# The second attention score of a graph layer: from a product with a repeated weight column to quarter-tile matmuls on a column already computed

## The chip, the cores and the metric

One core of a Trainium2 chip runs the whole network. The metric is device time in microseconds (us), the median of the runs of a kernel. Engines are named as in the profile: PE is the matmul engine (TensorE), PEld its weight loads, DVE the vector engine, ACT the scalar engine, POOL GpSimd, SP the engine that issues most DMAs.

## What is computed

x has 128 graphs of 64 nodes with 256 features; `adj` is one 64 x 64 adjacency with a full diagonal, shared by all. Four layers follow each other, each of the form x = x + layer(relu(layernorm(x))). Layers 0 and 1 are multi-head attentions, layer 3 a gated recurrence of three steps. The change is in layer 2, the graph attention:

```python
h = einsum('bnc,cf->bnf', x, W)
s1 = einsum('bnf,f->bn', h, a1); s2 = einsum('bnf,f->bn', h, a2)
e = leaky_relu(s1[:, :, None] + s2[:, None, :], 0.2) * mask
h_prime = einsum('bij,bjf->bif', softmax(e, axis=2), h)
return elu(h_prime + beta * h)
```

So s1 is needed once per row i, and s2 has to stand along the row: every row i of a graph needs the same 64 values s2[j].

## The kernel before

**Tiles.** The 8192 rows are 64 tiles of 128 rows, two graphs to a tile: partitions 0 to 63 are one graph, 64 to 127 the other. Four tiles make a chunk (`CT` = 4), and there are 16 chunks. A product in near-fp32 accuracy is written by `product` (L91 to L101): each operand is split into a high and a low part (`Parts`), and three matmuls per 128 rows of depth add up hi x hi, lo x hi and hi x lo. With a depth of 256 a `product` is 6 matmuls. All of them carry the line L99 in the profile. Plain fp32 matmuls and transposes carry their own lines.

**The graph layer of one chunk.** PE transposes the normalised rows into `g_hT`; ACT and DVE split them. `graph_product` multiplies each of the four tiles by `g_w`, which is W with two more columns, W a1 and W a2, so each tile yields 258 columns: 256 of h, then s1, then s2. Tiles 0 and 2 go to one PSUM bank (`bank`), tiles 1 and 3 to the next; `copy_hw` on ACT (L782) brings each to `hw` in SBUF and counts `hw_copied`, and a bank's second tile waits for the copy of its first. `graph_s2` (L1479) then builds s2 along the rows in another way: a stationary `wa2`, the column W a2 repeated 128 times, times the moving `g_hT` of all four tiles. That is one `product` with 512 columns, written to the first of the two banks, and it waits for the third copy, which frees that bank. `graph_scores` on DVE (L1119) adds to it column `D` of `hw` (s1), then leaky relu, mask and row maximum; POOL subtracts the maximum, ACT takes the exponential, DVE normalises to `att`, PE transposes it (L1486) and multiplies it by `hw` (L1494).

**Where it stands.** Chunks 0 and 1 pass the graph layer at the end of layer 1, in a stretch written out by hand (L1612 to L1642), in which the score banks called `high` serve as PSUM. The other 14 chunks pass it inside the recurrence: `halves` runs groups of two chunks, a group is six halves (three steps for two chunks in turn), and `half(s)` has, on each engine, the recurrence's work for one step of one chunk, with pieces of the graph layer of a later chunk put between. Halves 1 and 3 of a group carry `graph_a`. PE's order in them is: transposes (L1512), u3 products, `graph_rows`, adjacency aggregation (L1553, 64 fp32 matmuls of 64 x 64 x 64, one in each quarter of the array in turn), u5 products, `graph_product` 0 and 1, w4 products, `graph_product` 2 and 3, w3 products, `graph_s2`, w5 products. A group of weight products (u3, u5, w3, w4, w5) is 12 matmuls of 512 columns. ACT's order is: ..., copies 0 and 1 of `hw`, two copies of h (L854), two tanh of r (L859), copies 2 and 3 of `hw`. DVE's is: ..., update of h, r sums (L1225), z sums (L1236), `graph_scores`. The next half begins on DVE with the r product (L1196) and the low part of it (L1198), for which the u5 products wait.

**Other lines.** `wa2` is made once, in the iteration after the first of layer 1: its high part on ACT (L735), its low part on DVE (L1040). The profile names that tile `wa`.

Of the kernel before, what the change touches and what calls it, by code (L numbers as in the profile page):

```python
# [7 lines left out]
ALU = mybir.AluOpType  # L8
ACT = mybir.ActivationFunctionType
AX = mybir.AxisListType  # L10

B, N, D = 128, 64, 256
HEADS = 8
HD = D // HEADS
P = 128
# [3 lines left out]
CT = 4  # L19
# [8 lines left out]
def wait(eng, sem, count):  # L28

    if not isinstance(count, int) or count > 0:  # L30
        eng.wait_ge(sem, count)
# [28 lines left out]
def f32(ap):  # L60
    return ap.bitcast(F32)
# [56 lines left out]
def network(nc, x, ident, psum, layers, a, out):  # L118
# [9 lines left out]
    with Phase(nc) as ctx:  # L128
# [57 lines left out]
        wT["u5"] = Parts(plan, "u5T", [P, FT, D], start["stage"])  # L186
        wa_terms = sb("wa_terms", [P, FT, 2 * D], F32, start["stage"] + 4096)
        g_w = Parts(plan, "g_w", [P, FT, WX], start["stage"] + 4096)
        wa2 = Parts(plan, "wa2", [P, FT, P], start["stage"] + 8256)
        u_stage = w_stage[:, 0, :, :]  # L190
        y_neg = w_stage[:, 0, :, :].rearrange("p o (c d) -> p (o c) d", d=D)
        tok = w_stage[:, 1, :, :].rearrange("p o (c d) -> p (o c) d", d=D)
# [263 lines left out]
        with nc.Block() as block:  # L456
# [184 lines left out]
            def _(act):  # L641
# [70 lines left out]
                def body(i, par, lay):  # L712
                    if exists(i - 1):
                        copy_pT(i)
                    if exists(i + 1):
                        split_high(i + 1)
                    o_normalise(i, par, lay)
                    if exists(i):
                        for r in range(R - 1):
                            exponential(i, par, r)  # L720
                    if exists(i - 1):
                        o_high(i - 1)
                    if exists(i):
                        exponential(i, par, R - 1)
                    if isinstance(i, int):
                        if i == CHUNKS - 1:
                            weight_high(0)
                            weight_high(1)
                            act.wait_ge(wa_steps, 2)
                            act.activation(g_w.hi[:], w_ext[:], ACT.Copy).then_inc(gw_hi_ready, 1)  # L730
                        if i == CHUNKS:
                            weight_high(2)
                        if i == CHUNKS + 1:
                            act.wait_ge(x_biased, CHUNKS)
                            act.activation(wa2.hi[:], w_ext[:, :, D + 1:D + 2].to_broadcast([P, FT, P]), ACT.Copy)\  # L735
                                .then_inc(gw_hi_ready, 1)
                        if i == CHUNKS + 2:
                            weight_high(3)
                            weight_high(4)
                    if isinstance(i, int) and i == -1:  # L740
                        act.wait_ge(small_loaded, 16 * len(small))
                    if exists(i + 1):
                        copy_projection(i + 1, 0, qT, lay)
                    if exists(i + 2):
                        normalise(i, par, lay)
                    if exists(i + 1):
                        copy_projection(i + 1, 1, kT, lay)
                        copy_v(i + 1, 1 - par)
                    if isinstance(i, int) and i == -1:
                        act.wait_ge(w_loaded[3], 16)  # L750
                        act.activation(parts[0]["o"].hi[:], stage[:, 3, :, :], ACT.Copy).then_inc(w_hi_ready, 1)
                        act.activation(bv_rows[:], col_bias[:, 2, :].unsqueeze(2).to_broadcast([P, FT, P]), ACT.Copy)\
                            .then_inc(bv_spread, 1)
                    if isinstance(i, int) and i == CHUNKS - 3:
                        act.wait_ge(w1_loaded, 16 * len(names))
                        for n in range(len(names)):
                            act.activation(parts[1][names[n]].hi[:], stage[:, n, :, :], ACT.Copy)\
                                .then_inc(w_hi_ready, 1)
# [20 lines left out]

                def copy_hw(c, t, psum=ring, bank=2, dst=hw):  # L780
                    act.wait_ge(hw_ready, c * CT + t + 1)
                    act.activation(dst[:, t, :], psum[:, bank + t % 2, 0:WX], ACT.Copy).then_inc(hw_copied, 1)  # L782

                def g_exponential(c):
                    act.wait_ge(e_shifted, c + 1)
# [122 lines left out]
            def _(dve):  # L908
# [101 lines left out]
                def later_weights(i):  # L1010
                    if i == CHUNKS - 2:
                        dve.wait_ge(w_added_loaded, 16 * 3)
                        dve.tensor_tensor(w_stage[:, :, :, 0:D], w_stage[:, :, :, 0:D], w_stage[:, :, :, D:2 * D], ALU.add)\
                            .then_inc(halves_added, 1)
                        dve.wait_ge(later_loaded, 16 * 4)
                        for n in range(2):
                            last = dve.tensor_tensor(wa_terms[:, :, n * D:(n + 1) * D], w_ext[:, :, 0:D],
                                                     a_rows[:, n, :].unsqueeze(1).to_broadcast([P, FT, D]), ALU.mult)
                        last.then_inc(wa_steps, 1)
                        dve.wait_ge(wa_steps, 1)  # L1020
                        for n in range(2):
                            last = dve.reduce_sum(w_ext[:, :, D + n], wa_terms[:, :, n * D:(n + 1) * D], AX.X)
                        last.then_inc(wa_steps, 1)
                    if i == CHUNKS - 1:
                        weight_low(0)
                        weight_low(1)
                        dve.wait_ge(gw_hi_ready, 1)
                        dve.tensor_tensor(g_w.lo[:], w_ext[:], f32(g_w.hi[:]), ALU.subtract).then_inc(gw_lo_ready, 1)
                    if i == CHUNKS:
                        weight_low(2)  # L1030
                        dve.wait_ge(b_loaded, 16 * 5)
                        for n, (wb, ub) in enumerate(((0, 3), (1, 3), (2, 4))):
                            dve.tensor_tensor(bias[:, n, :], b_stage[:, wb, :], b_stage[:, ub, :], ALU.add)\
                                .then_inc(b_ready, 1)
                        dve.wait_ge(b_ready, 3)
                        for n in range(2):
                            dve.tensor_scalar(bias_half[:, n, :], bias[:, n, :], 0.5, None, ALU.mult).then_inc(b_ready, 1)
                    if i == CHUNKS + 1:
                        dve.wait_ge(gw_hi_ready, 2)
                        dve.tensor_tensor(wa2.lo[:], w_ext[:, :, D + 1:D + 2].to_broadcast([P, FT, P]), f32(wa2.hi[:]),  # L1040
                                          ALU.subtract).then_inc(gw_lo_ready, 1)
                    if i == CHUNKS + 2:
                        weight_low(3)
                        weight_low(4)
# [73 lines left out]

                def graph_scores(c, psum=ring, bank=2, src=hw):  # L1119
                    dve.wait_ge(s2_ready, c + 1)  # L1120
                    dve.wait_ge(hw_copied, (c + 1) * CT)
                    for g in range(2):
                        rows = slice(g * N, (g + 1) * N)
                        s2 = psum[rows, bank, :].rearrange("p (t g j) -> p t g j", g=2, j=N)[:, :, g, :]
                        last = dve.tensor_tensor(e[rows, :, :], s2,
                                                 src[rows, :, D:D + 1].to_broadcast([N, CT, N]), ALU.add)
                    last.then_inc(e_sum, 1)
# [168 lines left out]
            def _(pe):  # L1296
# [164 lines left out]
                def moving(parts_):  # L1461
                    return [pair(parts_, slice(None), k, slice(None)) for k in range(FT)]
# [13 lines left out]
                    stat = [pair(g_hT, slice(None), k, slice(t * P, (t + 1) * P)) for k in range(FT)]  # L1476
                    product(pe, psum[:, bank + t % 2, 0:WX], stat, moving(g_w)).then_inc(hw_ready, 1)

                def graph_s2(c, psum=ring, bank=2):  # L1479
                    pe.wait_ge(hw_copied, c * CT + 3)  # L1480
                    product(pe, psum[:, bank, :], moving(wa2), moving(g_hT)).then_inc(s2_ready, 1)

                def graph_attT(c, psum=ring, bank=2):
                    pe.wait_ge(att_ready, c + 1)
# [17 lines left out]
                def half(s):  # L1502
# [74 lines left out]
                        for m in range(FT):  # L1577
                            product(pe, ring[:, m, :], columns(wT["w4"], m), moving(agg)).then_inc(r_ready, 1)
                    if s.graph_a is not None:
                        for t in (2, 3):  # L1580
                            pe.wait_ge(hw_copied, s.graph_a * CT + t - 1)
                            graph_product(s.graph_a, t)
                    if s.graph_b is not None:
                        graph_aggregate(s.graph_b)
                    if not s.last:
# [30 lines left out]
                graph_rows(0, high)  # L1616
                values(T - 1, 1)
                pe.wait_ge(g_hT_lo_ready, FT)
                pe.wait_ge(gw_lo_ready, 2)
                pe.wait_ge(s_masked, T * R)  # L1620
                for t in range(CT):
                    wait(pe, hw_copied, t - 1)
                    graph_product(0, t, high, 2)
                graph_s2(0, high, 2)
                p_transposes(T, 0)
# [3 lines left out]
                graph_attT(0, high, 2)  # L1629
                pe.wait_ge(g_hT_lo_ready, 2 * FT)  # L1630
                for t in range(CT):
                    if t >= 2:
                        pe.wait_ge(hw_copied, CT + t - 1)
                    graph_product(1, t, high, 0)
                graph_s2(1, high, 0)
                graph_aggregate(0, high, 2)
                o_products(T + 1, 1)
                graph_attT(1, high, 0)
# [62 lines left out]
```

## Time and profile before

| what | value |
|---|---|
| median of 3 runs | 1570.43 us (1569.55 to 1574.69) |
| profiled execution: its time, its span | 1572.46 us, 1570.4 us |
| PE busy | 1483.0 us, 94% of the span |
| DVE busy | 1243.8 us, 79% |
| ACT busy | 993.3 us, 63% |
| POOL busy | 534.6 us, 34% |
| chain that ended last, PE's share | 69% |

The profile is of one execution. Its span runs from the first to the last instruction; its time has 2.06 us more around the span. Busy shares are means over stages with different limits, so they tell less than the rows of a single stage.

### The profile page before, as it was taken

How to read it: one execution, taken by the hardware profiler on the slowest of the kernel's cores; microseconds unless marked ns; L12 is line 12 of the kernel's file. 1: busy time of each engine (PE TensorE's matmuls, PEld its weight loads, DVE VectorE, ACT ScalarE, POOL GpSimd, SP SyncE). 2: the span in 40 equal slices, each digit the busy share in tenths (PEclk: the TensorE clock that was granted, in tenths of full speed). 3: DMA queues.
4: the chain of work that ended last, by engine and by line, in shares of the span. 5: the costliest groups of instructions: out<-in, count | busy, mean ns of one | idle time of the engine just before them, and what ended most of it. 6: DMA issues, size and time to landing. Idle time of an engine off the chain costs nothing.

```text
span 1570.4 us, 45103 instructions
## 1 busy us (share of the span) xinstructions
PE 1483.0 (94%) x18552; PEld 1259.4 (80%) x18552; DVE 1243.8 (79%) x2511; ACT 993.3 (63%) x1793; POOL 534.6 (34%) x622
## 2 busy tenths in 40 slices
PE   3899999899999997699999999999999999999997
PEld 3789989799888886488788788788788788787885
DVE  3787887988899997588788788788788788888766
ACT  3676767667777775566666666666666566666553
POOL 1667767667788885311111111111101111111000
PEclk9999999999999999799999999999999999999999
DMA  9200000002233224100000000000000000000000
GB/s 255 84 3 0 0 0 1 16 16 43 56 59 74 53 55 56 28 1 1 28 1 1 29 1 1 29 1 1 28 1 1 28 1 1 28 2 1 28 2 27
DMA packets 36805, 40.86 MB, mean 26 GB/s; under 512 B 11840, under 2 KB 31808, under 8 KB 36672
## 3 DMA queue, kind: packets, MB, share of 16 engines
q0 software_dynamic: 4608, 16.78, 5.7%
q1 hardware_dynamic: 32064, 22.10, 5.0%
q8 instruction: 109, 1.79, 0.5%
q14 instruction: 24, 0.20, 0.0%
HBM read 13.71 MB, written 8.39 MB: 14 GB/s over the span
## 4 chain that ended last, share of the span: by engine, by line
PE 69%; DVE 16%; issue 5%; POOL 5%; ACT 4%; DMA 1%; SPq 0%; DVEq 0%; POOLq 0%; ACTq 0%
PE ring L99 32%; PE scores L99 22%; PE scores L1553 3%; PE ring L1347 2%; PE scores L1311 2%; DVE total L957 2%; POOL s L530 2%; PE ring L1512 2%; PE ring L1494 2%; PE ring L1384 1%; DVE hv L1186 1%; DVE hv L1184 1%; PE ring L1602 1%; DVE r L1225 1%; PE ring L1467 1%
## 5 line engine op out<-in xcount | busy, mean ns | idle before, releaser
L530 POOL TENSOR_TENSOR s<-s,mx 128x512 f32<-128x512 f32 x128 | 138.4, 1110 | 48.1 <-DVE mx L953 48.0
L536 POOL TENSOR_TENSOR s<-s,rtotal 128x512 f32<-128x512 f32 x128 | 131.5, 1058 | 36.4 <-DVE rtotal L959 36.2
L594 POOL TENSOR_TENSOR r_var_eps<-r_mean_var,eps 128x4 f32<-128x4 f32 x16 | 8.2, 510 | 371.1 <-DVE r_mean_var L1107 371.1
L669 ACT ACTIVATE s<-s 128x512 f32<-128x512 f32 x128 | 78.4, 642 | 77.6 <-POOL s L530 77.6
L1198 DVE TENSOR_TENSOR rhp_lo<-r,rhp_hi 128x1024 fp32r<-128x1024 f32 x48 | 58.8, 1226 | 70.6 <-ACT rhp_hi L816 70.6
L948 DVE SCALAR_TENSOR_TENSOR s<-scores,mask 128x512 f32<-128x512 f32 x128 | 87.0, 680 | 35.0 <-PE scores L1311 35.0
L808 ACT ACTIVATE later_w<-ring 128x512 f32<-128x512 f32 x64 | 34.8, 596 | 114.2 <-PE ring L1512 114.2
L841 ACT ACTIVATE hv<-scores,bias 128x512 f32<-128x512 f32 x96 | 66.2, 690 | 57.1 <-PE scores L99 57.1
L1206 DVE TENSOR_TENSOR agg_lo<-scores,agg_hi 128x512 fp32r<-128x512 f32 x96 | 61.8, 685 | 50.1 <-ACT agg_hi L835 49.6
L681 ACT ACTIVATE pT<-ring 128x512 f32<-128x512 f32 x128 | 66.1, 603 | 46.9 <-PE ring L1347 46.9
L859 ACT ACTIVATE r<-r,bias_half 128x512 f32<-128x512 f32 x96 | 64.3, 716 | 44.7 <-DVE r L1225 44.7
L953 DVE TENSOR_REDUCE mx<-s 128x8 f32<-128x512 f32 x128 | 87.9, 686 | 4.4
L99 PE MATMUL scores<-rhp_hi,u5T_hi 128*128 128x512 f32 x192 | 81.0, 422 | 1.8 <-DVE rhp_lo L1198 1.8
L957 DVE TENSOR_REDUCE total<-s 128x8 f32<-128x512 f32 x128 | 82.5, 645 | 0.0
L594 POOL TENSOR_TENSOR g_var_eps<-g_mean_var,eps 128x4 f32<-128x4 f32 x16 | 7.3, 458 | 211.4 <-DVE g_mean_var L1107 211.4
L99 PE MATMUL ring<-agg_hi,w4T_hi 128*128 128x512 f32 x192 | 78.7, 410 | 0.0
L99 PE MATMUL scores<-agg_hi,w3T_hi 128*128 128x512 f32 x192 | 78.3, 408 | 0.0
L99 PE MATMUL scores<-agg_hi,w5T_hi 128*128 128x512 f32 x192 | 77.0, 401 | 0.0
L99 PE MATMUL ring<-agg_lo,w4T_hi 128*128 128x512 f32 x192 | 76.0, 396 | 0.0
L99 PE MATMUL ring<-agg_hi,w4T_lo 128*128 128x512 f32 x192 | 76.0, 396 | 0.0
L99 PE MATMUL scores<-rhp_lo,u5T_hi 128*128 128x512 f32 x192 | 75.9, 396 | 0.0
L99 PE MATMUL scores<-agg_hi,w5T_lo 128*128 128x512 f32 x192 | 75.8, 395 | 0.0
(295 smaller groups left out, 5170.3 us busy)
## 6 DMA issues: line engine op xcount, KB each, us to landing
x<-beta_less_one POOLq DMA_DIRECT2D x16, 512.0 KB, 4.6
x<-o POOLq DMA_DIRECT2D x16, 512.0 KB, 6.5
out_x<-x SPq DMA_DIRECT2D x16, 512.0 KB, 2.9
x<-in_x SPq DMA_DIRECT2D x1, 6656.0 KB, 30.4
later_w<-in_L_gnn_w_w SPq DMA_DIRECT2D x3, 512.0 KB, 6.8
x<-in_x SPq DMA_DIRECT2D x1, 1024.0 KB, 10.4
stage<-in_L_gnn_w_qkv SPq DMA_DIRECT2D x3, 256.0 KB, 3.1
x<-in_x SPq DMA_DIRECT2D x1, 512.0 KB, 4.0
```

The source lines that it names most:

```text
L99: last = pe.matmul(out, s, m, start=(begins and n == 0), stop=(ends and n == len(terms) - 1))
L530: pool.tensor_tensor(sr, sr, mx[:, r, :].unsqueeze(2).to_broadcast([P, CT * 2, N]), ALU.subtract).then_inc(s_shifted, 1)
L536: pool.tensor_tensor(sr, sr, rtotal[:, r, :].unsqueeze(2).to_broadcast([P, CT * 2, N]), ALU.mult).then_inc(p_ready, 1)
L669: act.activation(s[:, par, r, :, :, :], s[:, par, r, :, :, :], ACT.Exp).then_inc(p_exp, 1)
L681: act.activation(pT[:, r, :, :].rearrange("p t q -> p (t q)"), ring[:, r, :], ACT.Copy).then_inc(pT_copied, 1)
L841: act.activation(hv[:, m, :], high[:, 2 + m, :], ACT.Tanh, bias=bias[:, 2, m:m + 1])\
L859: act.activation(r[:, m, :], r[:, m, :], ACT.Tanh, bias=bias_half[:, 1, m:m + 1], scale=0.5)\
L948: dve.scalar_tensor_tensor(sr(par, r), scores[:, r, :].rearrange("p (a k) -> p a k", k=N), SCALE, masks[layer_of(i, lay)][:].unsqueeze(1). ...
L953: dve.reduce_max(mx[:, r, :], sr(par, r), AX.X).then_inc(s_max, 1)
L957: dve.reduce_sum(total[:, r, :], sr(par, r), AX.X).then_inc(p_total, 1)
L1198: dve.tensor_tensor(rhp.lo[:], r[:], f32(rhp.hi[:]), ALU.subtract).then_inc(rh_lo_ready, 1)
L1206: dve.tensor_tensor(agg.lo[:].rearrange("p m (t g q) -> p g m t q", t=CT, g=2)[:, g], high[:, g, :].rearrange("p (m t q) -> p m t q", m=FT ...
```

## The change

`graph_s2` no longer multiplies `wa2` by `g_hT`. It takes s2 from the last column of `hw`, where `graph_product` has put it already as a column (one value per node, on the partitions). For each tile and each graph g of the tile, the 64 values `hw[own, t, D+1]` repeated 64 times are the stationary, and a 64 x 64 block of the identity is the moving operand; the result has s2[j] in column j of every one of 64 rows. These are 8 plain fp32 matmuls of 64 x 64 x 64 per chunk, in two quarters of the array by turns (rows and columns 0 to 63 for g = 0, 64 to 127 for g = 1). The first graphs' results go to the first bank, the second graphs' to the next bank, so both banks must be free and all four copies done. `copy_hw` counts once per two tiles, so tile 2 now waits for copies 0 and 1 together. `wa2` and the two instructions that made it are gone.

```diff
-        wa2 = Parts(plan, "wa2", [P, FT, P], start["stage"] + 8256)
...
-                        if i == CHUNKS + 1:
-                            act.wait_ge(x_biased, CHUNKS)
-                            act.activation(wa2.hi[:], w_ext[:, :, D + 1:D + 2].to_broadcast([P, FT, P]), ACT.Copy)\
-                                .then_inc(gw_hi_ready, 1)
...
-                    act.activation(dst[:, t, :], psum[:, bank + t % 2, 0:WX], ACT.Copy).then_inc(hw_copied, 1)
+                    done = act.activation(dst[:, t, :], psum[:, bank + t % 2, 0:WX], ACT.Copy)
+                    if t % 2 == 1:
+                        done.then_inc(hw_copied, 1)
...
-                    if i == CHUNKS + 1:
-                        dve.wait_ge(gw_hi_ready, 2)
-                        dve.tensor_tensor(wa2.lo[:], w_ext[:, :, D + 1:D + 2].to_broadcast([P, FT, P]), f32(wa2.hi[:]),
-                                          ALU.subtract).then_inc(gw_lo_ready, 1)
...
-                    dve.wait_ge(hw_copied, (c + 1) * CT)
+                    dve.wait_ge(hw_copied, (c + 1) * FT)
...
-                        s2 = psum[rows, bank, :].rearrange("p (t g j) -> p t g j", g=2, j=N)[:, :, g, :]
+                        s2 = psum[rows, bank + g, 0:CT * N].rearrange("p (t j) -> p t j", j=N)
...
-                def graph_s2(c, psum=ring, bank=2):
-                    pe.wait_ge(hw_copied, c * CT + 3)
-                    product(pe, psum[:, bank, :], moving(wa2), moving(g_hT)).then_inc(s2_ready, 1)
+                def graph_s2(c, psum=ring, bank=2, src=hw):
+                    wait_apart(pe, hw_copied, (c + 1) * FT)
+                    for t in range(CT):
+                        for g in range(2):
+                            own = slice(g * N, (g + 1) * N)
+                            last = pe.matmul(psum[own, bank + g, t * N:(t + 1) * N],
+                                             src[own, t, D + 1:D + 2].to_broadcast([N, N]), ident[own, own],
+                                             start=True, stop=True)
+                    last.then_inc(s2_ready, 1)
...
-                        for t in (2, 3):
-                            pe.wait_ge(hw_copied, s.graph_a * CT + t - 1)
-                            graph_product(s.graph_a, t)
+                        pe.wait_ge(hw_copied, s.graph_a * FT + 1)
+                        graph_product(s.graph_a, 2)
+                        graph_product(s.graph_a, 3)
...
-                    wait(pe, hw_copied, t - 1)
+                    wait(pe, hw_copied, t // 2)
                     graph_product(0, t, high, 2)
...
-                    if t >= 2:
-                        pe.wait_ge(hw_copied, CT + t - 1)
+                    pe.wait_ge(hw_copied, FT + t // 2)
                     graph_product(1, t, high, 0)
-                graph_s2(1, high, 0)
+                graph_s2(1, high, 0, hw_next)
```

## Rows read from the trace of the kernel before

**Rows 1.** Busy time by stretch: one group of six halves; granted clock behind POOL.
```profile
core 0: us, PE busy (x) PEld busy (x) DVE busy (x) ACT busy (x) POOL busy (x), PEclk, DMA share, GB/s
1013.06:1128.63 115.57, 113.75 (x908) 93.30 (x909) 92.41 (x166) 72.20 (x127) 12.86 (x18) 1.00 0.03 10
```

**Rows 2.** Chain that ended last, in order of time, in one group: start, us, what.
```profile
1016.99 1.09 PE scores L1553 x64
1018.08 2.99 PE scores L99 x12
...
1026.73 2.79 PE scores L99 x12
1029.52 1.39 PE ring L99 x6
...
1033.69 0.87 PE ring L1512 x8
...
1044.64 1.73 PE ring L1494 x8
...
1069.04 1.39 PE ring L99 x6
```

**Rows 3.** Groups of PE by form, and the instructions of L1553 (ns min/median/max).
```profile
L99 PE MATMUL ring<-g_hT_hi,wa_hi 128*128 128x512 f32 x28 | 11.0, 392 | 0.0
...
L1553 PE MATMUL scores<-adjT,later_w x2048: 218/218/267, 690.1 to 1542.0; 64*64 64x64 f32 x187
```

**Rows 4.** Timeline of ACT in halves 1 and 3: copies of hw.
```profile
1022.54 0.39 ACT L782 ACTIVATE hw<-ring 128x258 f32<-128x258 f32 x1 [0.32 <-PE ring L99]
...
1027.76 0.64 ACT L782 ACTIVATE hw<-ring 128x258 f32<-128x258 f32 x2
...
1067.49 0.64 ACT L782 ACTIVATE hw<-ring 128x258 f32<-128x258 f32 x2
```

**Rows 5.** Timeline of PE in halves 1 and 2: third tile's product, u5 products.
```profile
1025.13 0.28 PE L99 MATMUL ring<-g_w_hi,g_hT_hi 128*128 128x258 f32 x1
...
1038.34 0.50 PE L99 MATMUL scores<-rhp_hi,u5T_hi 128*128 128x512 f32 x1
```

**Rows 6.** Timeline of DVE in halves 1 and 2, idle time before in brackets.
```profile
1030.94 0.86 DVE L1125 TENSOR_TENSOR e<-ring,hw 64x256 f32<-64x256 f32 x2 [0.70 <-PE ring L99]
...
1033.09 1.22 DVE L1196 SCALAR_TENSOR_TENSOR r<-r,h_b 128x1024 f32<-128x1024 f32 x1
1036.23 1.23 DVE L1198 TENSOR_TENSOR rhp_lo<-r,rhp_hi 128x1024 fp32r<-128x1024 f32 x1 [1.93 <-ACT rhp_hi L816]
```

**Rows 7.** Timelines of PE and ACT around chunks 0 and 1, ahead of the recurrence.
```profile
602.88 0.42 PE L99 MATMUL scores<-g_w_hi,g_hT_hi 128*128 128x258 f32 x1
...
603.12 0.39 ACT L782 ACTIVATE hw<-scores 128x258 f32<-128x258 f32 x1 [0.90 <-PE scores L99]
...
604.98 0.39 ACT L782 ACTIVATE hw<-scores 128x258 f32<-128x258 f32 x1 [0.33 <-PE scores L99]
...
606.20 0.27 PE L1347 MATMUL ring<-ident,s 128*128 128x128 f32 x1
...
616.96 0.31 PE L99 MATMUL scores<-g_w_hi,g_hT_hi 128*128 128x258 f32 x1
...
617.15 0.39 ACT L782 ACTIVATE hw_next<-scores 128x258 f32<-128x258 f32 x1 [0.33 <-PE scores L99]
...
618.63 0.39 ACT L782 ACTIVATE hw_next<-scores 128x258 f32<-128x258 f32 x1 [0.33 <-PE scores L99]
...
619.86 1.89 PE L1494 MATMUL scores<-hw,attT 128*128 128x256 f32 x8
```

**Rows 8.** Making of wa2 (timelines of ACT, DVE) and the chain there.
```profile
347.00 0.40 ACT L735 ACTIVATE wa_hi<-w_ext 128x256 fp32r<-128x256 f32 x1
...
350.21 1.13 DVE L1040 TENSOR_TENSOR wa_lo<-w_ext,wa_hi 128x256 fp32r<-128x256 f32 x1
...
344.58 8.52 PE ring L99 x48
```

More of the change, by code:

```diff
@@ L1618, in _ @@
                 pe.wait_ge(g_hT_lo_ready, FT)
-                pe.wait_ge(gw_lo_ready, 2)
+                pe.wait_ge(gw_lo_ready, 1)
                 pe.wait_ge(s_masked, T * R)
                 for t in range(CT):
-                    wait(pe, hw_copied, t - 1)
+                    wait(pe, hw_copied, t // 2)
                     graph_product(0, t, high, 2)
```

## The prediction, as it was made before the result was known

> **What bounds the kernel now.** I read the busy time by stretch first. In a group of six halves PE is busy 113.75 of 115.57 us at a granted clock of 1.00, the full level of 2.4 GHz; DVE has 92.41, ACT 72.20 [rows 1]. So in the recurrence PE's own instructions are the time, and a matmul less there is time less unless a wait takes its place. The chain of waits says the same, instruction by instruction: in the stretch shown it never leaves PE, and `graph_s2` stands on it with its full 1.39 us, between the w3 and the w5 products [rows 2]. The groups by form give the count: each of the six matmuls of `graph_s2` appears 14 times over the recurrence (one group of two is 28), a mean of 392 ns from start to end, overlapping its neighbours [rows 3]; on the chain six take 1.39 us, 0.232 each [rows 2]. Then I read the timelines of ACT, DVE and PE around `graph_s2`, for what the new waits can hold up.
>
> **The change part by part.**
>
> *Removed on PE.* Six matmuls of 512 columns per chunk: 1.39 us on the chain [rows 2], 14 times in the recurrence, twice ahead of it.
>
> *Added on PE.* Eight fp32 matmuls of 64 x 64 x 64 per chunk. The trace has the same shape and type in L1553: 64 of them take 1.09 us of the chain, 17 ns each, but these go round all four quarters of the array [rows 2], so each quarter is used again after 68 ns. The new ones go round two quarters. What sets the 17 ns isn't shown. If it is the rate at which matmuls start, eight take 0.14 us. If it is the time a quarter is taken, two quarters give one matmul per 34 ns, and eight take 0.27 us. If neighbours in different quarters don't overlap at all, they take 8 x 68 = 0.55 us. The nearest row without quarters is L1512, eight fp32 transposes over the whole array in 0.87 us, 109 ns each [rows 2]: eight like that make 0.87 us. I take 0.27: it is the reading in which the row's own turn of four quarters carries over with nothing added. To that comes the change between whole array and quarters. The 12 products behind L1553 take 2.99 us, the same 12 behind other products 2.79 [rows 2]: 0.20 us per passage. Sum 0.47 us; bounds 0.14 (no cost of changing) and 1.07 (0.87 + 0.20). Saved per chunk: 1.39 - 0.47 = 0.92 us; bounds 1.25 and 0.32. Times 14: 12.9 us; bounds 17.5 and 4.5.
>
> On fp32 the trace and a page can be weighed. L1494, fp32 of 256 columns, takes 1.73 us for eight, 0.216 each, where the split products take 0.232 for 512 [rows 2]: 1.9 times per column, weight load included. The Trainium skill, "FP8 and Floating Point Precision", section "TensorE Precision Notes", has true fp32 as four passes through the array. By that rule a 64-column matmul is an estimated 4 x 64/512 x 0.232 = 0.116 us, and eight in two quarters 0.46 us; with the 0.20 the saving would be 0.73 us a chunk, 10.2 us in 14. The row of the same shape decides against it here, since four quarters at 0.116 each would start one per 29 ns, and L1553 starts one per 17.
>
> On the start of small matmuls a second page speaks against the change. The Trainium skill, "TensorE: Matmul & The Clock Gate", section "Back-to-back issue gap", puts matmuls of 1 to 64 columns at about 25 ns apart, or about 62 ns where the sequencer's microcode handles each. By 62 ns eight would be an estimated 0.50 us and the saving 0.69 a chunk; by 25 ns nothing of the 34 changes. The 17 ns of L1553 lie under both.
>
> *The repeated column as stationary.* It reads one element 64 times per partition. No row shows a weight load of that kind; L1553's stationary reads 64 neighbours. I take the same cost; the bounds above hold it.
>
> *The wait on all four copies.* Before, `graph_s2` needed the third copy, now it needs the fourth. In half 1 copies 2 and 3 run from 1027.76 for 0.64, so end at 1028.40 [rows 4], and `graph_s2` starts on the chain at 1029.52 [rows 2]: 1.1 us to spare. In half 3 they end at 1068.13 [rows 4], 0.9 before it starts at 1069.04 [rows 2]. Nothing ahead of `graph_s2` is changed, so this stays hidden. Behind the wait stand the w5 products and the next half; each microsecond by which the copies came later than now, beyond that slack, would be a microsecond of PE.
>
> *Tile 2's wait on copies 0 and 1.* Copy 1 ends at 1022.93 [rows 4], tile 2's product starts at 1025.13 [rows 5]: hidden by the w4 products, which are 2.8 us.
>
> *What comes sooner, and what is late next.* DVE sat idle 0.70 us for s2 before its two adds at 1030.94 [rows 6]; PE's s2 would be there 0.92 sooner, so DVE starts 0.70 sooner and its queue sets it. The adds keep 64 x 256 elements each, so 0.86 us. Then follow the r product and its low part, which ended at 1037.46 [rows 6], while PE's u5 products start at 1038.34 [rows 5]: 0.88 us to spare. If that chain didn't move at all, PE would come 0.92 sooner and wait 0.04. It does move: DVE waits 1.93 us there for ACT [rows 6], which waits for PE's transposes. So the saving passes through.
>
> *Chunks 0 and 1.* Here the coarser counts are not hidden. Chunk 0: tile 2's product started at 602.88, copy 1 ended at 603.51, so it starts 0.6 later; copy 3 ended at 605.37, so then about 605.97, and the new `graph_s2` ends some 0.47 behind, about 606.45, where PE had gone on at 606.20 [rows 7]: 0.25 lost. Chunk 1: tile 2's product at 616.96 against copy 1's end at 617.54, 0.6 late; copy 3 ends at 619.02 + 0.6, `graph_s2` about 620.1, where PE had gone on at 619.86 [rows 7]: 0.25 lost. Together +0.5 us; bounds 0 and 1.0.
>
> *wa2's making.* 0.40 us of ACT and 1.13 us of DVE [rows 8], once, while the chain is 8.52 us of PE products from 344.58 to 353.10 [rows 8], which end after both. Nothing gained; 1.1 us if the chain went through DVE there.
>
> **The sum.** -12.9 + 0.5 = -12.4 us, from 1572.46, the profiled execution's time (span 1570.4 and 2.06 around it), to 1560.1. That execution is 2.03 above the median of the runs, so against 1570.43 I forecast 1558.0, 0.79% faster.
>
> **Rivals.**
>
> *A: the quarters don't overlap, or the repeated column loads slowly.* Each matmul at the whole array's 109 ns: saving 0.32 x 14 = 4.5, less 0.5 to 1.0, so about 1567. At the 68 ns of a quarter it would be 0.64 x 14 - 0.5 = 8.5, 1562, which I count to the forecast. For it: two quarters by turns appear nowhere in the trace. Against it: the 17 ns of L1553.
>
> *B: the saving is turned into a wait.* The place is the wait on the fourth copy in halves 1 and 3. The copies would have to end about 1.8 to 2.0 us later, relative to PE, than they do. Or a wait I don't see in the next half takes the 0.92. Either gives 1570. Against it: the chain never leaves PE here, and the slacks are 0.9 to 1.1 and 0.88.
>
> *C: slower.* A single matmul of this shape takes 218 ns from start to end [rows 3]. If each of the eight had to end before the next, as when one quarter's load waits for the other's result, they would be 1.74, with the change 1.94 us, 0.55 more than now, 7.7 us over 14 chunks: 1578. It decides from 0.15 us a matmul on, (1.39 - 0.20) / 8. Against it: in L1553 and the transposes the next starts long before the last ends; for it: only that a repeated element as stationary isn't in the trace.
>
> **How the numbers follow.** Forecast 0.75, A 0.09, B 0.08, C 0.08. The forecast's own range is 1553 (17.5 saved, nothing lost: 1552.9) to 1563. The range to give takes in A: 1553 to 1567, which leaves out most of B and C, 0.16. About 0.3%, 4.7 us, is what a measurement can tell from no change, so 1565.7 is the edge: faster is the forecast and the better part of A's spread, 0.78; within 0.3% the rest of A and B, 0.14; slower C, 0.08.
>
> **What would show it.** A group of six halves takes 115.57 - 1.84 = 113.7 us, at a clock of 1.00. The new matmuls' eight stand on the chain with about 0.3 us, and the w5 products behind them with 2.99 in place of 2.79. DVE's wait before the adds in halves 1 and 3 is gone; ACT's copies 2 and 3 end before PE comes to `graph_s2`. The stretch from 600 to 620 is longer by about half a microsecond. Wrong it would be if `graph_s2` took over 0.6 us, if PE showed an idle time before it, or if u5 waited for DVE.

## The result, and the profile after

| what | before | changed |
|---|---|---|
| median | 1572.54 us (14 runs) | 1564.51 us (14 runs) |
| ratio of changed to before | | 0.9952, 95% interval 0.9941 to 0.9962 |
| profiled execution: time, span | 1572.46, 1570.4 us | 1564.52, 1562.8 us |

The change saves 7.5 us, 6.0 to 9.3 by the interval. The forecast was 12.4 us. The time lies inside the stated range of 1553 to 1567, but above the forecast's own part of it, which ended at 1563. The forecast counted from the 1570.43 of three runs, and 14 runs of the kernel before have 1572.54; by the time saved, 7.5 us stand at the very edge of that part (1570.43 - 1563 = 7.4). A second comparison gave 0.9957 (0.9939 to 0.9975).

The chain that ended last, in order of time, in half 1 of the same group as in [rows 2], for the changed kernel (start, us, what):

```profile
1022.97 2.79 PE scores L99 x12
1025.76 0.61 PE ring L1477 x16
1026.37 2.99 PE scores L99 x12
1029.35 0.88 PE ring L1511 x8
```

Where six matmuls stood with 1.39 us there is now 0.61, and the w5 products behind them take 2.99 in place of 2.79: together 0.81, so 0.58 saved, not 0.92. The count is what to look at: x16, for eight matmuls in the code. All records of the line in the recurrence (ns min/median/max):

```profile
L1477 PE MATMUL ring<-ident,hw x224: 217/218/267, 682.1 to 1408.5; 64*64 64x64 f32 x112
```

224 over 14 chunks is 16 a chunk. The busy time of the group that answers to [rows 1]:

```profile
core 0: us, PE busy (x) PEld busy (x) DVE busy (x) ACT busy (x) POOL busy (x), PEclk, DMA share, GB/s
1009.30:1124.03 114.73, 112.62 (x928) 92.03 (x929) 92.35 (x166) 72.02 (x126) 12.85 (x18) 1.00 0.03 10
```

PE has 20 records more (928 for 908, ten per second score) and is busy 1.13 us less, at the same full clock. The group is 0.84 us shorter, where the forecast had 1.84: two second scores give 1.16, and PE stands 0.49 us in place of 0.19 at the return of the loop that ends the group.

The timelines of ACT, PEld and PE in half 1, which answer to [rows 4]:

```profile
1024.00 0.64 ACT L777 ACTIVATE hw<-ring 128x258 f32<-128x258 f32 x2
...
1025.68 0.54 PEld L1477 LDWEIGHTS ring<-ident,hw 64*64 64x64 f32 x16 [0.36 <-issue]
1025.68 0.68 PE L1477 MATMUL ring<-ident,hw 64*64 64x64 f32 x16
```

The last copy ends at 1024.64, about a microsecond before PE needs it, so the new wait is hidden. DVE, which answers to [rows 6]:

```profile
1026.51 0.86 DVE L1118 TENSOR_TENSOR e<-ring,hw 64x256 f32<-64x256 f32 x2
...
1031.89 1.22 DVE L1191 TENSOR_TENSOR rhp_lo<-r,rhp_hi 128x1024 fp32r<-128x1024 f32 x1 [2.02 <-ACT rhp_hi L813]
```

Its wait of 0.70 us before the adds is gone, as forecast.

Ahead of the recurrence the copies now stand on the chain (chunks 0 and 1, against [rows 7]):

```profile
601.35 0.40 ACT hw L777
...
603.53 0.39 ACT hw L777
...
603.97 0.68 PE scores L1477 x16
...
615.59 0.39 ACT hw_next L777
...
617.77 0.39 ACT hw_next L777
...
618.21 0.68 PE scores L1477 x16
```

**Where the 7.7 us of the two spans come from.** In the recurrence 14 x 0.58 = 8.1 less. From the first graph product (600.14 before, 598.36 after) to the end of PE's long wait at the recurrence's start, 54.71 us became 55.20: 0.5 lost. The w4 products stand close behind that wait, in which PE is idle for 8.9 us before and 9.8 after, and start at the lower level of the clock: the granted clock was 0.50 from 654.85 to 658.40 in the kernel before and from 653.56 to 659.40 in the changed one, and 1.00 and 0.99 behind. The chain has them so in the kernel before:

```profile
656.82 3.78 PE ring L99 x12
660.60 5.60 PE scores L99 x24
```

and in the changed kernel:

```profile
655.53 4.86 PE ring L99 x12
660.39 5.60 PE scores L99 x24
```

That is 1.1 lost, but this piece moved between 3.72 and 4.93 us over the profiles of this study, 3.72 in a second profile of the changed kernel. The stretch before the first graph product was 1.8 shorter; that point lay between 598.4 and 605.3 over all profiles. About 0.7 went elsewhere, 0.4 of it at the four returns of the loop (from the start of the w5 products that end an iteration to the next u3 products: 3.24 to 3.87 us before, 3.30 to 3.80 after). So only the 8.1 and part of the 0.5 are the edit's.

### The profile page after: what moved, and what is told of

Its sections match the earlier page's. It is cut to its first block, busy times and chain, and to the rows that moved or that the text cites. A ratio compares the mean times of both kernels' runs of the same rounds, so it can differ in the third digit from the quotient of the medians.

```text
span 1562.8 us, 45412 instructions
## 1 busy us (share of the span) xinstructions
PE 1475.4 (94%) x18712; PEld 1250.7 (80%) x18712; DVE 1242.6 (80%) x2510; ACT 992.2 (63%) x1792; POOL 533.9 (34%) x622
## 4 chain that ended last, share of the span: by engine, by line
PE 68%; DVE 15%; issue 5%; POOL 5%; ACT 4%; DMA 1%; SPq 0%; DVEq 0%; POOLq 0%; ACTq 0%
PE ring L99 31%; PE scores L99 22%; PE scores L1552 3%; PE ring L1340 2%; PE scores L1304 2%; DVE total L954 2%; POOL s L529 2%; PE ring L1511 2%; PE ring L1493 2%; PE ring L1377 1%; DVE hv L1179 1%; DVE hv L1177 1%; PE ring L1601 1%; DVE r L1218 1%; POOL rstd L520 1%
## 5 line engine op out<-in xcount | busy, mean ns | idle before, releaser
L99 PE MATMUL scores<-agg_lo,w5T_hi 128*128 128x512 f32 x192 | 75.9, 395 | 0.0
```

The costliest lines, as they stand in the source:

```text
L99: last = pe.matmul(out, s, m, start=(begins and n == 0), stop=(ends and n == len(terms) - 1))
```

## The experiments

My theory after the result: a plain fp32 matmul is two instructions on PE, so the term of the sum has twice the count. Rivals: a repeated column loads slowly; the passage between whole array and quarters costs more than 0.20; each start takes 38 ns whatever the quarter.

**Whole-array transposes.** Four transposes spread the column over all 128 rows, in the layout of the kernel before.

```diff
-                        s2 = psum[rows, bank + g, 0:CT * N].rearrange("p (t j) -> p t j", j=N)
+                        s2 = psum[rows, bank, :].rearrange("p (t g j) -> p t g j", g=2, j=N)[:, :, g, :]
...
-                        for g in range(2):
-                            own = slice(g * N, (g + 1) * N)
-                            last = pe.matmul(psum[own, bank + g, t * N:(t + 1) * N],
-                                             src[own, t, D + 1:D + 2].to_broadcast([N, N]), ident[own, own],
-                                             start=True, stop=True)
+                        last = pe.transpose(psum[:, bank, t * P:(t + 1) * P],
+                                            src[:, t, D + 1:D + 2].to_broadcast([P, P]), ident[:])
```

> Second score by four whole-array transposes of the repeated column, in place of eight quarter matmuls; the layout and bank of the kernel before. My theory (sixteen instructions): a plain fp32 matmul is two instructions on PE, a transpose one, so four instructions at 0.10 to 0.11 us and no passage between whole array and quarters: 0.44 us per chunk against 0.81 in the changed kernel and 1.39 before. Saving 0.95 x 14 = 13.3, less 0.5 ahead of the recurrence: 12.8 us, ratio to the kernel before 0.992. Rival (the repeated column loads slowly): each transpose takes 0.15 us or more, 0.6 per chunk and up, ratio 0.995 or above.

Ratio 0.9936 (0.9916 to 0.9956). The chain in half 1:

```profile
1028.36 0.44 PE ring L1475 x4
1028.79 2.80 PE scores L99 x12
```

Four records, 0.109 us each, the time of a transpose of ordinary rows in [rows 2], and nothing added to the w5 products. So the repeated column costs nothing extra here. The ratio is about 10 us saved, where 12.8 were expected; its interval takes 12.8 in.

**Whole-array matmuls.** The same with `pe.matmul` in place of `pe.transpose`.

> Second score by four plain fp32 matmuls over the whole array. My theory: eight instructions of 128 columns at about 0.11 us, 0.87 per chunk, no passage: about what the quarters cost with theirs, saving 0.52 x 14 - 0.5 = 6.8 us, ratio 0.9957. Rival (the passage and not the number of instructions is what I sized too small): eight instructions as eight cheap starts, 0.3 us per chunk, ratio 0.991.

Ratio 0.9986 (0.9968 to 1.0004). The chain:

```profile
1031.67 0.89 PE ring L1475 x8
1032.56 2.81 PE scores L99 x12
```

Eight records for four matmuls, 0.111 each: the very step from one instruction to two, with the operands unchanged. The row is as expected, and the rival with cheap starts falls. The total came out smaller than the row: 0.48 x 14 = 6.7 were saved in the recurrence's second scores, but this profile has 2.3 us more from the first graph product to chunk 1's adds (22.25 for 19.92) and again a slow piece (4.93) at the recurrence's start.

**One quarter at a time.**

```diff
-                    for t in range(CT):
-                        for g in range(2):
+                    for g in range(2):
+                        for t in range(CT):
```

> The eight quarter matmuls in another order: four tiles in one quarter, then four in the other. My theory: a quarter is taken some 70 to 76 ns by each of the two instructions of a matmul, and two quarters by turns give one start per 38 ns; in a row sixteen take 1.1 to 1.2 us, with the passage 1.4, so nothing is left of the gain: ratio 0.999 to 1.001. Rival (38 ns is what any such instruction takes to start): no change from the changed kernel, 0.995.

Ratio 0.9986 (0.9970 to 1.0003). The chain:

```profile
1031.09 0.89 PE ring L1477 x16
1031.98 2.99 PE scores L99 x12
```

Neither number was right: 0.89 lies between 0.61 and the 1.1 to 1.2 expected. The start times of the records tell why. Behind the first two of a quarter they stand about 58 ns from one to the next within that quarter, and the second quarter's first record starts (1031.305) before the last three of the first have started (the last at 1031.47). So the two overlap for a part of the time even in this order. In the changed kernel the starts come in pairs 5 to 8 ns apart, one in each quarter, a pair every 58 ns; in L1553 in bursts of four, 7 ns apart, a burst every 59 ns. So an instruction takes its quarter for 58 ns, not for the 68 I had read off, and quarters run beside each other.

**Neighbouring columns as stationary**, wrong data for the second score:

```diff
-                                             src[own, t, D + 1:D + 2].to_broadcast([N, N]), ident[own, own],
+                                             src[own, t, 0:N], ident[own, own],
```

> The stationary is 64 neighbouring columns of hw and not one column repeated (so the second score is wrong data). My theory: the chain shows the sixteen instructions with 0.61 us as in the changed kernel. Rival (a repeated column loads slowly): they fall toward 16 x 17 ns, 0.27 us.

```profile
1026.30 0.61 PE ring L1477 x16
```

The same 0.61; the repeated column is out.

**Half the tiles**, so half the matmuls (`for t in range(FT)` in `graph_s2`); the other two tiles get no second score.

> Only the first two of the four tiles get their second score (the other two add what is left in the bank), so four quarter matmuls in place of eight. If a matmul is two instructions of 58 ns to its quarter, the chain shows eight instructions with 0.61 - 4 x 58 = 0.38 us, which is near the 0.27 that the prediction gave to eight; if the cost were mostly paid once, it stays near 0.5.

```profile
1027.61 0.38 PE ring L1477 x8
```

0.38, as expected.

**The matmuls twice** (`for t in list(range(CT)) * 2`).

> The eight quarter matmuls are issued twice (the second time over the same results). My theory after the first runs: one instruction of 64 columns takes a quarter 58 ns, two quarters run side by side, and the rest of the 0.81 us is paid once at the edges: 16 more instructions are 8 x 58 = 0.46 us more, the chain shows 1.07 in place of 0.61, and the w5 products behind 2.99 as before. Rival (38 ns for each start): 0.61 more, 1.22.

```profile
1043.74 1.08 PE ring L1477 x32
1044.82 2.99 PE scores L99 x12
```

1.08, so the rival with 38 ns for each start (1.22) falls. The three counts lie on one line: 0.15 us + 58 ns for each instruction in a quarter, with two quarters at once: 4, 8 and 16 make 0.38, 0.61 and 1.08. The 0.15 is paid once: in the changed kernel the second start in a quarter comes 106 ns behind the first in place of 58, and the next product 150 ns behind the last pair. L1553 lies on it too: 64 over four quarters, 0.15 + 16 x 0.058 = 1.08, and [rows 2] have 1.09. The total of this run, 1594.10 us, is far above what the second scores add; see the last section.

**The waits alone.** The product with `wa2` stays; the coarse counts and the wait on all four copies are those of the change.

```diff
...
-                def graph_s2(c, psum=ring, bank=2):
-                    pe.wait_ge(hw_copied, c * CT + 3)
+                def graph_s2(c, psum=ring, bank=2, src=hw):
+                    wait_apart(pe, hw_copied, (c + 1) * FT)
...
```

> The product with the repeated weight column stays; only the coarse counts and the wait on all four copies are the changed kernel's. My theory: nothing in the recurrence, where copies 2 and 3 end 0.9 to 1.1 us before PE gets there: the chain shows six matmuls with 1.39 us and no idle time before. Ahead of the recurrence, the stretch from the first product to the adds of chunk 1, 19.92 us in the kernel before, grows by 1.5 to 2.4, as the product of 1.39 now starts behind the fourth copy. Rival (the new wait costs in the recurrence): a group of six halves is longer by 0.2 us or more per second score.

1578.59 us in its one run (before, on that chip, 1573.87 in the median). In the recurrence:

```profile
1035.72 1.39 PE ring L99 x6
1037.11 2.79 PE scores L99 x12
```

A group (1019.27 to 1134.84) is 115.57 us, to the hundredth that of [rows 1]. Ahead of the recurrence the copies stand on the chain, and the stretch to chunk 1's adds grew from 19.92 to 22.97:

```profile
604.89 0.39 ACT hw L782
...
607.67 0.39 ACT hw L782
608.11 1.65 PE scores L99 x6
```

3.1 us is more than the 1.5 to 2.4 expected. About 0.6 of it is the clock: the products of chunk 0's tiles 2 and 3 take 2.32 us here at a granted clock of 0.71, where the changed kernel has 1.72 at 1.00. The waits are free in the recurrence and dear in the two layers written out by hand, where the short new second score pays most of them back (0.68 us for 1.65, twice).

**The weight column still made.** The changed kernel with the two instructions of [rows 8] put back, unused.

> The changed kernel, but the two instructions that made the repeated weight column stay, unused. My theory: they lay beside PE's chain, so the steps of layer 1 around them stay at 17.1 and 18.0 us from one set of scores to the next, and the adds and products of the rest don't move. Rival (their removal gave part of the gain): the step is 0.4 to 1.1 us longer.

1566.97 us in its one run; from the scores of one iteration of layer 1 to the next 17.15 and 18.00 us, where the changed kernel has 17.06 and 18.01 and the kernel before 17.05 and 18.00; 20.62 us to chunk 1's adds, where the changed kernel has 20.58. Their removal gave nothing that shows.

**Transposes with counts per copy**, run twice. The whole-array transposes above, with the copies of `hw` counted one by one and tiles 2 and 3 waiting as in the kernel before. Against the run with transposes:

```diff
...
-                    done = act.activation(dst[:, t, :], psum[:, bank + t % 2, 0:WX], ACT.Copy)
-                    if t % 2 == 1:
-                        done.then_inc(hw_copied, 1)
+                    act.activation(dst[:, t, :], psum[:, bank + t % 2, 0:WX], ACT.Copy).then_inc(hw_copied, 1)
...
```

> Four whole-array transposes, and hw counted per copy again, so that tile 2 waits for copy 0 alone and tile 3 for copy 1, as in the kernel before. In the recurrence nothing changes from the run with whole-array transposes (0.44 us per chunk). Ahead of it the two graph layers of chunks 0 and 1 lose less: from the first product to the second score's adds of chunk 1, 20.78 us with coarse counts, 20.0 to 20.3 here. Ratio to the kernel before 0.992 to 0.994. Rival (the coarse counts cost nothing): 20.8 again.

Ratio 0.9920 (0.9896 to 0.9943). The chain, ahead of the recurrence and in it:

```profile
600.56 5.17 PE scores L99 x24
605.75 0.40 ACT hw L777
```

```profile
1024.94 0.44 PE ring L1473 x4
1025.38 2.80 PE scores L99 x12
```

All four tiles' products stand in one piece again, and 19.68 us lead to chunk 1's adds, 1.1 less than with coarse counts and 0.2 less than in the kernel before. Beside the changed kernel on one chip:

> The changed kernel itself, on the same chip as the next run, to be held against it. Saving 0.58 us per second score in the recurrence, some 0.5 lost ahead of it: ratio to the kernel before 0.995.

> Four whole-array transposes with hw counted per copy, a second time, on the same chip as the changed kernel. My theory: 0.44 us per second score against 0.81, 5.2 us less over 14 chunks, and 0.6 to 0.9 us less ahead of the recurrence: 5 to 6 us faster than the changed kernel, ratio to the kernel before 0.992. Rival (the gain ahead of 0.81 is lost in waits): the same as the changed kernel.

The changed kernel had 0.9957 (0.9939 to 0.9975), a median of 1566.42; this version 0.9905 (0.9874 to 0.9936), 1559.50. It beats both kernels, by some 14 and some 7 us of the medians.

## Why the prediction was right or wrong

- **That PE bounds the recurrence and the saving passes through:** right. Each second score gave its full 0.58 us, the new wait and DVE's chain took none of it. The run with the waits alone shows by itself that the new waits cost nothing in the recurrence.
- **Removed, 1.39 us:** right.
- **Added, "eight take 0.27 us":** wrong, and this is the step that failed. `graph_s2` has eight matmuls in the code, but sixteen instructions on PE. The clue was in the rows: I took the 64 records of L1553 for 64 matmuls, though its four loops in the code (4 x 2 x 2 x 2) write 32. So 17 ns is the price of half a matmul, and 0.27 was too small by two terms: sixteen instructions of 58 ns in two quarters are 0.46, and 0.15 at the edges, for which the sum had nothing, is paid once. Measured: 0.61. The prediction's own sign of being wrong, `graph_s2` over 0.6 us, came true. Its upper bound had the same miscount: the eight transposes of L1512 are eight records, but eight plain matmuls like them would be sixteen, an estimated 1.78 us by the 0.111 of the run with whole-array matmuls.
- **The passage, 0.20:** right on the chain (2.99 for 2.79). By start times it is 0.09 at the end of the products before and 0.11 in those behind.
- **The four passes of fp32, which I set aside:** they fit. Two instructions of 58 ns are 0.116 us a matmul, the estimate that the four passes of the Trainium skill, "FP8 and Floating Point Precision", section "TensorE Precision Notes", gave. The row with which I refuted it, one start per 17 ns, was the miscounted one, and so was L1494: its eight records are four matmuls in the code, so it is 3.7 and not 1.9 times per column. Whole-array matmuls agree: 2 x 0.111 for 128 columns is 3.8 times the 0.058 that 128 columns of the split products' 0.232 for 512 make. And the price goes by the columns, so it is no fixed start: 58, 111 and 216 ns a record at 64, 128 and 256 columns.
- **The start of small matmuls:** the Trainium skill, "TensorE: Matmul & The Clock Gate", section "Back-to-back issue gap", has 25 ns or 62 ns apart. Starts 5 to 8 ns apart in different quarters contradict both here; within one quarter they stand 58 ns apart.
- **Chunks 0 and 1, +0.5 us:** 0.66 at chunk 1's adds and 0.49 at the end of PE's wait; 1.37 in the second profile of the changed kernel. The mechanism is as described, its size varies with the clock there: in that second profile the products of chunk 0's tiles 2 and 3 take 2.43 us at a granted clock of 0.66, in the first 1.72 at 1.00, and that is the whole difference.
- **wa2's making, nothing:** right.
- **The sum:** with 0.58 for 0.92, 14 x 0.58 - 0.5 = 7.6 us, next to the measured 7.5. That the time fell inside the range is owed to its width, which took in rival A. A named the right place, but not the cause: the quarters do overlap and the column loads normally. That its reading of 0.55 us for eight came near the measured 0.61 is luck. B and C did not occur.

## What to carry to other kernels

Before a row's mean is used as the price of a matmul, divide its count by the count in the code's loops: plain fp32 matmuls stand twice in the records, transposes once. Where PE only has to spread or move fp32 values, a transpose over the whole array does it with one record where a plain matmul has two (0.44 us for 0.89 here), and it spares the passage to quarters. A coarser semaphore count is free where the work between is long (the w4 products here), and costs where the same code is written out with nothing between.

## What the runs showed that I had not expected

The run with the matmuls twice has 117.89 to 119.63 us in each of the four groups that hold a return of the rolled loop, and 114.92 in the unrolled one behind them. The changed kernel has 114.50 to 115.00 and 113.99 there, so less the 0.93 us of its two longer second scores each return lost 2.5 to 4.0 us more. PE's timeline shortly after one return, and the busy time around it:

```profile
1143.50 0.40 PE L99 MATMUL ring<-hp_b_hi,u3T_hi 128*128 128x512 f32 x1
1146.17 0.50 PE L99 MATMUL ring<-hp_b_lo,u3T_hi 128*128 128x512 f32 x1 [2.27 <-issue]
```

```profile
core 0: us, PE busy (x) PEld busy (x) DVE busy (x) ACT busy (x) POOL busy (x), PEclk, DMA share, GB/s
1142.00:1151.00 9.00, 6.50 (x43) 4.60 (x45) 1.34 (x3) 4.18 (x7) 0.00 (x0) 0.81 0.19 62
```

PE stands 2.27 us in the middle of twelve products without any wait that the profile shows, and the granted clock falls behind it: 0.81 on the mean of the stretch, 0.50 from 1146.85 to 1150.20, the lower level of 1.2 GHz. The first of the four groups has the stall (2.08 us) without the fall of the clock, and loses least. Over the whole run the queue of instructions carries 115 packets:

```profile
q8 instruction: 115, 1.88, 0.5%
```

The changed kernel has 110, the kernel before 109. From one return to the next it is 10 packets, 9 in the changed kernel and in the kernel before, and the loop body has some 64 matmul and load records per group more than the changed kernel's. So each iteration fetches one block of instructions more, and a packet runs from 1143.74 for about 1 us, where PE stands. The Trainium skill, "Runtime: NRT & Kernel Launch", section "Instruction fetch mechanics", says that an engine's instruction memory is refilled in blocks of 256 instructions, 16 KiB, and that PE's holds 2048. The packets of 16 KiB agree with it. That the fetch is the cause of the stall was not tested on its own.
